# First attention of a two-layer block: the norm of its output by split squares, ones products, Ln and Exp

## The edit

The norm is computed another way, and the order of all pieces of the stage is a new one.

- `take_out` makes three passes for each half: the square as fp32r high part `sq_hi`; o with bias and gain in one (`gain` holds g x sqrt(128) x 256 and its product with bo); and the full square, in place in the PSUM bank.
- `low_squares` on DVE subtracts the high part from the bank and gives `sq_lo`.
- `sum_squares` on PE, now for each half, multiplies a 128 x 128 matrix of ones with `sq_hi` and `sq_lo`, 512 columns each, into the same bank. The sum over the channels then stands on all partitions, so no spreading is needed.
- `log_norm` and `invert_norm` on ACT apply Ln and Exp(-0.5 x) in place in the bank. `scale_out` takes the smaller of the bank and a constant, and multiplies by o.
- `floor_norm`, `inverse_norm` and `spread_norms` go. The SCALE of the reference moves from `invert_k` into `copy_vo`.
- `less_max` is cut into `max_q` and `less_max`, `invert_sum` into `sum_q` and `invert_sum`, each with a tick of its own.
- Exp and Ln stand in one table set, loaded by hand at the start; a set with tanh is loaded ahead of the first tanh.
- The batch has 128 ticks where it had 32, and every number of the table is new. `mix_heads` and `make_out` wait for the other half's `scale_out` than before, as the banks of the halves are now read by it the other way round. `see_x1` waits for its own previous one.

```
-TICKS = 4
+TICKS = 16
 AT = {
...
-    "max_k2": -48, "scale_out1": 63, "max_k3": -39, "invert_k": 4, "row_stats": -33, "see_x1": 75, "scale_out0": 59,
+    "max_k2": -141, "scale_out1": 268, "max_k3": -111, "invert_k": 119, "row_stats": -165, "see_x1": 440,
...
             def mix_heads(i):
...
-                done(pe, o_scaled, 2 * (i - 1))
+                done(pe, o_scaled, 2 * (i - 1) + 1)
...
-            def sum_squares(i):
-                done(pe, o_taken, 2 * i + 1)
-                for t in range(KT):
-                    mm = nc.tensor.matmul(o_bank[1][:, t:t + 1], sq[:, t * P:(t + 1) * P], ones[:, 0:1], start=True, stop=True)
-                mm.then_inc(n_ready, 1)
-            def spread_norms(i, half):
-                done(pe, n_powed, i)
-                for t in range(KT // 2):
-                    at = half * (KT // 2) + t
-                    mm = nc.tensor.transpose(o_bank[half][:, t * P:(t + 1) * P], n_inv[:, at:at + 1].to_broadcast([P, P]),
-                                             ident[:, :])
-                mm.then_inc(n_spread, 1)
+            def sum_squares(i, half):
+                done(pe, sq_split, 2 * i + half)
+                nc.tensor.matmul(o_bank[1 - half][:, :], ones[:, :], sq_hi[:, half * HALF:(half + 1) * HALF], start=True,
+                                 stop=False)
+                nc.tensor.matmul(o_bank[1 - half][:, :], ones[:, :], sq_lo[:, :], start=False,
+                                 stop=True).then_inc(sq_summed, 1)
...
             def take_out(i, half):
                 done(act, out_made, 2 * i + half)
+                done(act, sq_summed, 2 * (i - 1) + half)
...
-                nc.scalar.activation(sq[:, half * HALF:(half + 1) * HALF], o_bank[1 - half][:, :], ACT.Square, bias=bo[:, :])
-                nc.scalar.activation(o_sb[i % 2][:, half * HALF:(half + 1) * HALF], o_bank[1 - half][:, :], ACT.Identity,
-                                     bias=bo[:, :]).then_inc(o_taken, 1)
+                bank = o_bank[1 - half][:, :]
+                nc.scalar.activation(sq_hi[:, half * HALF:(half + 1) * HALF], bank, ACT.Square, bias=bo[:, :])
+                nc.scalar.activation(o_sb[i % 2][:, half * HALF:(half + 1) * HALF], bank, ACT.Identity,
+                                     bias=gain[:, 1:2], scale=gain[:, 0:1])
+                nc.scalar.activation(bank, bank, ACT.Square, bias=bo[:, :]).then_inc(o_taken, 1)
+            def log_norm(i, half):
+                done(act, sq_summed, 2 * i + half)
+                bank = o_bank[1 - half][:, :]
+                nc.scalar.activation(bank, bank, ACT.Ln, scale=NORM_SHIFT ** 2).then_inc(n_logged, 1)
+            def invert_norm(i, half):
+                done(act, n_logged, 2 * i + half)
+                bank = o_bank[1 - half][:, :]
+                nc.scalar.activation(bank, bank, ACT.Exp, scale=-0.5).then_inc(n_inverted, 1)
...
-            def less_max(n):
+            def max_q(n):
                 done(dve, q_ready, 2 * n + 1)
                 qv = q_wide[:, :].rearrange("p (h d) -> p h d", d=D0)
                 nc.vector.tensor_reduce(q_neg[n % 2][:, :], qv, AX.X, ALU.max, negate=True).then_inc(q_maxed, 1)
+
+            def less_max(n):
+                qv = q_wide[:, :].rearrange("p (h d) -> p h d", d=D0)
                 done(dve, q_maxed, n)
...
-                nc.vector.reciprocal(k_inv[:, :], k_sum[i % NKS][:, :]).then_inc(k_summed, 1)
-                done(dve, k_summed, i)
-                nc.vector.tensor_scalar(k_inv[:, :], k_inv[:, :], float(D0) ** -0.5, None, ALU.mult).then_inc(k_inverted, 1)
+                nc.vector.reciprocal(k_inv[:, :], k_sum[i % NKS][:, :]).then_inc(k_inverted, 1)
...
+            def low_squares(i, half):
+                done(dve, o_taken, 2 * i + half)
+                done(dve, sq_summed, 2 * i + half - 1)
+                nc.vector.tensor_tensor(sq_lo[:, :], o_bank[1 - half][:, :],
+                                        sq_hi[:, half * HALF:(half + 1) * HALF].bitcast(F32),
+                                        ALU.subtract).then_inc(sq_split, 1)
...
-                nc.vector.scalar_tensor_tensor(o, o, g_scaled[:, :], o_bank[half][:, :], ALU.mult, ALU.mult).then_inc(o_scaled, 1)
+                done(dve, n_inverted, 2 * i + half)
+                nc.vector.scalar_tensor_tensor(o, o_bank[1 - half][:, :], 1e12 / NORM_SHIFT, o, ALU.min, ALU.mult).then_inc(o_scaled, 1)
```

More of the change, by code:

```diff
@@ L103, in make_identity @@
                             pattern=[[-1, P]], channel_multiplier=1).then_inc(made, 1)
-TICKS = 4
+TICKS = 16
 TILE, PAIR, BATCH = TICKS, 2 * TICKS, KT * TICKS
-EVERY = {"norm_q": PAIR, "low_q": TILE, "turn_q": TILE, "add_to_c": TILE, "make_q": PAIR, "copy_q": TILE, "exp_q": PAIR, "invert_sum": PAIR, "less_max": PAIR}
+EVERY = {"norm_q": PAIR, "low_q": TILE, "turn_q": TILE, "add_to_c": TILE, "make_q": PAIR, "copy_q": TILE, "exp_q": PAIR, "sum_q": PAIR, "invert_sum": PAIR, "max_q": PAIR, "less_max": PAIR}
@@ L118 @@
-    "make_out1": 50, "make_out0": 43, "turn_q": 13, "mix_heads": 34, "make_k3": -35, "add_to_c": 3, "make_k1": -50,
-    "spread_norms1": 67, "spread_norms0": 63, "make_k0": -57, "make_k2": -44, "make_q": -7, "sum_squares": 56,
-    "make_vo": -40, "turn_first": 62, "up_first": 74, "turn_first_query": 77, "score_first": 86,
-    "turn_first_picked": 93, "mix_first": 97, "up_first_values": 97, "make_own_kv0": 32, "make_own_kv1": 38,
-    "make_own_kv2": 56, "make_own_kv3": 76, "make_routes": 51, "make_slot_values": 52, "make_route": 53,
@@ new lines @@
+    "load_ffn": -232, "load_first_x": -237, "load_first_small": -236, "load_own_ctxT": -519, "load_wkv": -239,
+    "load_slots": -238, "store_own_kv0": -235, "store_own_kv1": -234, "store_own_kv2": -233, "store_own_kv3": -231,
+    "row_scale": -100, "norm_q": 106, "add_x": 333, "low_q": 145, "low_xn": 31, "low_ctx": -221, "low_mix": 209,
+    "scale_gain": 85, "add_first": 335, "own_scale": 334, "make_out1": 272, "make_out0": 246, "turn_q": 126,
+    "mix_heads": 209, "make_k3": -68, "add_to_c": 82, "make_k1": -120, "make_k0": -164, "make_k2": -97, "make_q": 41,
@@ new lines @@
+    "sum_squares0": 295, "sum_squares1": 308, "make_vo": -165, "turn_first": 311, "up_first": 313,
+    "turn_first_query": 315, "score_first": 316, "turn_first_picked": 318, "mix_first": 319, "up_first_values": 320,
[3 rows of a table added]
+    "scale_mix": 50, "take_out1": 125, "copy_q": -33, "exp_q": -91, "make_xn": -169, "copy_c": 36, "exp_k0": -292,
+    "exp_k3": -213, "exp_k2": -249, "high_wq": -409, "copy_vo": -51, "high_uq0": 65, "high_uq1": 158,
+    "make_first_h": 161, "high_first": 166, "copy_first_query": 170, "copy_first_queryT": 172, "load_tanh": 165,
@@ L397, in layer0_attention @@
         ident = sb("ident", [P, P])
-        ones = sb("ones", [P, P])
+        ones = sb("ones", [P, P], F32R)
         bo, g = sb("bo", [P, 1]), sb("g", [P, 1])
         vo = sb("vo", [P, H0, P])
-        g_scaled = sb("g_scaled", [P, 1])
+        gain = sb("gain", [P, 2])
         consts = sb("consts", [P, 3])
@@ L883, in _ @@
         def _(act):
+            nc.scalar.preload_act_table_set(LN_EXP)
             act.wait_ge(wk_loaded, 16)
```

92 lines of the change are left out of this document (44 added, 48 removed), and 7 rows, old and new, of the table AT.

## The program it belongs to

```
def _L0_xattn_ref(q, k, v, Wq, Wk, Wv, Wo, bo, g):      # k and v are both ctx
    qh = jnp.einsum('bcn,oc->bon', q, Wq).reshape(b, HEADS, DIM_HEAD, -1)   # 8 heads of 64
    kh = ...Wk...; vh = ...Wv...
    qh = jax.nn.softmax(qh, axis=-2) * SCALE                                 # SCALE = 64 ** -0.5
    kh = jax.nn.softmax(kh, axis=-1)
    context = jnp.einsum('bhdn,bhen->bhde', kh, vh)
    out = jnp.einsum('bhde,bhdn->bhen', context, qh)
    out = out.reshape(b, HIDDEN, -1)
    out = jnp.einsum('bcn,oc->bon', out, Wo) + bo[None, :, None]
    norm = jnp.maximum(jnp.sqrt(jnp.sum(out * out, axis=1, keepdims=True)), 1e-12)
    return out / norm * g * np.sqrt(DIM)                                     # DIM = 128
...
x = x + _L0_xattn_ref(_layernorm(x, axis=-1), ctx_4096, ctx_4096, ...)
x = x + _L0_ffn_ref(_layernorm(x, axis=-1), ...)
x = x + _L1_xattn_ref(_layernorm(x, axis=-1), ctx_4096, ctx_4096, ...)
x = x + _L1_ffn_ref(_layernorm(x, axis=-1), L1_ffn_sign, L1_ffn_scale)
```

## Baseline

| | |
|---|---|
| median of 3 executions | 1359.17 us (1358.28 to 1359.27) |
| profiled execution: span of its slowest core, core 4 | 1364.2 us |
| spans of the 8 cores in it | 1344.7 to 1364.2 us |
| median span of cores 0 to 3, of cores 4 to 7 | 1351.1, 1358.1 us |
| mean granted TensorE clock of core 4 | 0.960 of full speed |
| busy, share of the span: PE, PEld, DVE, ACT, POOL | 94%, 71%, 83%, 70%, 73% |

### Profiler output for the unedited kernel

One profiled execution on the slowest core, in us unless ns is written; L12 is line 12 of the kernel. 1 busy time (PEld: TensorE's weight loads), 2 busy tenths in 40 slices (PEclk: granted clock), 3 DMA queues, 4 the chain that ended last, 5 costly groups with the idle time before them and its releaser, 6 DMA issues. The chain is left out here.

```text
span 1364.2 us, 19506 instructions; the slowest of 8 cores (1344.7 to 1364.2 us)
## 1 busy us (share of the span) xinstructions
PE 1284.8 (94%) x6442; PEld 965.0 (71%) x6442; DVE 1132.9 (83%) x1547; ACT 956.1 (70%) x1674; POOL 1000.3 (73%) x768
## 2 busy tenths in 40 slices
PE   4899999999999999999999999999989489988899
PEld 2577777777777777777777777777668266665787
DVE  4999999999999999999999999999863477867521
ACT  4588788778788778878788778877764356766400
POOL 2589999999999999999999999999884133225300
PEclk9999999999999999999999999999999699987788
DMA  4766655555565445555556455555911510136301
GB/s 129 149 135 152 161 124 132 128 124 127 110 135 128 108 109 112 126 130 124 113 125 134 113 109 108 126 128 111 221 44 43 163 66 17 39 108 209 108 24 39
DMA packets 166760, 156.57 MB, mean 115 GB/s; under 512 B 11906, under 2 KB 145860, under 8 KB 165380
## 3 DMA queue, kind: packets, MB, share of 16 engines
q1 hardware_dynamic: 166660, 155.33, 48.1%
HBM read 78.74 MB, written 9.44 MB: 65 GB/s over the span
## 5 line engine op out<-in xcount | busy, mean ns | idle before, releaser
L676 POOL TENSOR_TENSOR a_q_T_lo<-a_q_T_raw,a_q_T_hi 128x512 fp32r<-128x512 f32 x256 | 329.4, 1287 | 52.9 <-ACT a_q_T_raw L989 52.9
L759 PE MATMUL a_qT_and_c<-a_k_expT,a_ctxT 128*128 128x512 f32 x512 | 265.5, 600 | 3.5 <-issue 2.9
L668 POOL TENSOR_TENSOR a_q_sm<-a_q_sm,a_q_inv 128x1024 f32<-128x1024 f32 x128 | 243.9, 1905 | 8.0 <-DVE a_q_inv L1153 8.0
L988 ACT CAST a_q_T_hi<-a_qT_and_c 128x512 fp32r<-128x512 f32 x256 | 150.0, 586 | 94.6 <-PE a_qT_and_c L767 91.8
L767 PEld LDWEIGHTS a_qT_and_c<-a_ident,a_q_sm 128*128 128x128 f32 x1024 | 125.8, 144 | 67.0 <-issue 57.8
L974 ACT ACTIVATE a_k_exp<-a_k_bank,a_k_neg 128x1024 f32<-128x1024 f32 x126 | 141.5, 1123 | 42.9 <-DVE a_k_neg L1129 42.9
L1129 DVE TENSOR_REDUCE a_k_neg<-a_k_bank 128x1 f32<-128x1024 f32 x126 | 150.2, 1192 | 19.1 <-PE a_k_bank L95 19.1
L1149 DVE TENSOR_REDUCE a_q_sum<-a_q_sm 128x16 f32<-128x1024 f32 x128 | 153.8, 1201 | 13.1 <-ACT a_q_sm L979 13.1
L1143 DVE TENSOR_TENSOR a_q_sm<-a_q_wide,a_q_neg 128x1024 f32<-128x1024 f32 x128 | 156.7, 1224 | 4.4
L1140 DVE TENSOR_REDUCE a_q_neg<-a_q_wide 128x16 f32<-128x1024 f32 x128 | 150.6, 1176 | 10.4 <-PE a_q_wide L95 10.4
L767 PE MATMUL a_qT_and_c<-a_ident,a_q_sm 128*128 128x128 f32 x1024 | 155.6, 275 | 2.0 <-ACT a_q_T_raw L989 2.0
(11 more groups left out here) (287 smaller groups left out, 2935.5 us busy)
## 6 DMA issues: line engine op xcount, KB each, us to landing
a_k_expT<-a_k_blocks SPq DMA_DIRECT2D x512, 128.0 KB, 3.2
a_ctx_raw<-in_ctx_dram SPq DMA_DIRECT2D x32, 512.0 KB, 7.3
a_x<-in_x_dram SPq DMA_DIRECT2D x32, 512.0 KB, 6.4
a_ctxT<-in_ctx_T_dram SPq DMA_DIRECT2D x32, 512.0 KB, 4.7
b_wq_raw<-in_L_xattn_Wq_dram SPq DMA_DIRECT2D x8, 512.0 KB, 10.0
wo_raw<-in_L_xattn_Wo_dram SPq DMA_DIRECT2D x4, 1024.0 KB, 11.8
sign_raw<-in_L_ffn_sign_dram SPq DMA_DIRECT2D x4, 1024.0 KB, 13.4
x_scratch<-a_o SPq DMA_DIRECT2D x4, 512.0 KB, 2.8
```

Source lines behind the costliest of these rows:

```text
L668: nc.gpsimd.tensor_tensor(sm, sm, q_inv[n % 2][:, :].unsqueeze(2).to_broadcast([P, 2 * H0, D0]), ALU.mult).then_inc(q_normed, 1)
L676: nc.gpsimd.tensor_tensor(lo, raw, hi.bitcast(F32), ALU.subtract).then_inc(q_low, 1)
L759: nc.tensor.matmul(c_bank[:, :], ctxT[i % 2][:, m], k_expT[i % 2][:, m], start=(m == 0), stop=(m == KT - 1)).then_inc(c_step, 1)
```

## Measured

Run time went down by 3.1%.

The changed kernel takes **1317.73 us** (median of four executions, three of them between 1316.80 and 1317.86) against 1358.72 for the kernel before: ratio 0.9694, 95% interval 0.9677 to 0.9710, 41 us faster. The forecast was 1315.0 with a range from 1304 to 1341. The kernel before, run again beside runs 1 to 4 and 9 to 12, took 1358.6 to 1359.3 us.

A forecast was written before the change was run, and what follows sets the result against it. PE was taken as the bound, DVE 5% behind; the period falls from 30.78 to 29.3 us over 31 steps, 45.9 less, with 2 more at the stage's end: 1359.2 - 44 = 1315 us, range 1304 to 1341.

The forecast's parts named there:

- PE bounds, with 29.12 us: PE per batch: 30.78 less 1.70 for sum products and 0.88 for transposes, plus 0.92 for four ones products.
- DVE, 29.36 us: DVE per batch: 29.88 - 0.90 - 0.08 + 1.26 - 0.80, level with PE.
- The two reliefs: DVE per batch: k_inv scaling moved into vo, -0.90 us; q pieces set apart, -0.80 us.
- the 29.88 of before: DVE's work and unavoidable gaps per batch in the old kernel: period 30.78 less 0.90 us of three waits.
- The period of 29.3: Steady distance between mix_heads, taken 0.18 us over PE's sum for waits between nearly full engines.
- ACT, 28.4 us: ACT per batch: 24.65 plus 3.75 us for Square, Ln, Exp and a scale pointer; hidden, 0.9 us left.
- The loop from make_out1 to mix_heads: Path through the o banks: needs some 5.3 us, covered by 6.4 us of PE products, so it closes.
- The end of the stage, +2: Last batch through FFN start: own key and value pieces before turning h cost 2 us, from -3 to +10.
- That setting the q pieces apart gains nothing: First rival: DVE order saves nothing, DVE bounds at 30.16 us a batch, 1342 us; chance 0.22.
- That three nearly full engines hold each other up: Second rival: waits of about 1.4 us a batch keep the period at 30.7, 1359 us; chance 0.06.
- ACT as the bound: Third rival: six PSUM passes at 1.07 us make ACT's period 31.3, 1377 us, slower; chance 0.08.
- The change does what it says: Counter to the last rival, that the change fails its purpose; only the order could fail, counted under the second rival.

The follow-up runs named there:

- run 1: Changed kernel with the q pieces together again on DVE (maximum directly before its subtraction, sum before its reciprocal): 1324.2 us, ratio 0.9743 to the kernel before.
- run 2: Changed kernel with the scaling of k_inv back on DVE, once a batch, vo copied unscaled: 1327.8 us, ratio 0.9768 to the kernel before.
- run 3: Changed kernel with both the q pieces together and the k_inv scaling back on DVE: 1349.2 us, ratio 0.9954 to the kernel before.
- run 4: Kernel before with DVE's relief alone (vo takes the k_inv scaling, q pieces set apart), old norms: 1357.9 us, ratio 0.9986.
- run 9: Changed kernel with make_vo moved behind three of the first k pieces on PE: 1315.3 us.
- run 10: Run 9's kernel with the second attention's context loads ahead of SP's last shuffle and ACT's first roundings of those weights and contexts later: 1302.3 us.
- run 11: Run 10's kernel without the low part of the squares (no in-place Square, no subtraction, one ones product per half): 1287.9 us.
- run 12: Run 10's kernel with wqT's rounding and low part put behind the first context's rounding and first k maximum: 1300.0 us.
- run 5: Changed kernel with two more ones products ahead of each pair in sum_squares, four a batch: steady batch 30.03 us against 29.11, no total time given.
- run 7: Changed kernel without the second (low part) ones product of each half: steady batch 28.69 us against 29.11, no total time given.
- run 6: Changed kernel with take_out's Square and Identity done twice per half, four more ACT passes: steady batch 30.17 us against 29.11, no total time given.

## Looking back

### Why the forecast came out right, and where it missed

- **PE bounds, with 29.12 us**: shown (29.11; runs 5 and 7 move it by 0.23 and 0.21 us a product). The eight sum products and eight transposes went at their start-to-start price, the four new products came at theirs.
- **DVE, 29.36 us: 1.1 too high.** It has 28.3 (runs 1 to 3). The two reliefs were priced a little low, if at all: 1.70, against 1.71 by the waits of run 4 and 1.03 + 0.84 by the starts in run 3. low_squares costs 0.57 to 0.59 from start to start instead of 0.63, and scale_out, which was left unchanged, 0.57 in its new form instead of 0.63; that is 0.2. Most of the rest lies in the 29.88 of before, from which only the three large waits had been taken, not the small ones and not the overlap lost behind each.
- **The period of 29.3**: this is the step that was off. 0.18 us had been put on PE's sum for waits between two engines taken to be level. They are 0.8 us apart, and nothing is left on top.
- **ACT, 28.4 us**: 27.65 by its waits, or less. It stayed hidden. Pushed 2.48 us up it sets the pace, together with PE (run 6). The loop from make_out1 to mix_heads closed, in run 6 too with 1.2 us more in it.
- **The start, not priced: +4.7 us.** Missed. The new order on PE puts make_vo, with its wait for the slowest of its loads, first. It was there to be read in the order of the change, beside the time at which those loads land.
- **The end of the stage, +2: inside its range, the mechanism only in part.** Measured +3.4 on core 1, and -1.1 in the last two distances, where -3.0 was expected. The prediction compared the moved pieces of PE and DVE, and the own keys and values behind the last batch do show there. It left out SP and ACT: a load moved behind the last shuffle, while its first use kept its place. ACT's wait of 10.6 us raised PE's idle in the last distance from 4.8 to 10.9 us; that the distance grew by 0.8 us only comes from the 24 products that left it. Some 10 us of the possible gain were lost there (run 10).
- **Rivals.** That setting the q pieces apart gains nothing is refuted by run 1 (6 us, and 1.03 us a batch of work on DVE). That three nearly full engines hold each other up: no trace of it in the changed kernel, whose steady batches are equal to 0.01 us; with ACT fuller still some 0.3 us of it show (run 6). ACT as the bound: 1.5 us a batch away. The change does what it says.
- **The misses cancel.** On core 1 the forecast's parts were -42.9, -3.0 and +2, and the trace has -47.7, -1.1 and +3.4, with +4.7 at the start and +2.0 in the rest: 4.8 us more gain in the steady batches, 10 less elsewhere. The medians differ by 41.0 us, 3 less than forecast; 1317.7 against 1315.0 owes its closeness partly to that.

### What to carry to other kernels

In this pipeline with a fixed order PE, where it was full, set the batch to within 0.03 us of its sum of distances between starts (29.11 for 29.12, 30.03 for 30.04, 28.69 for 28.66), and the next engine cost nothing while its own sum lay 0.4 to 0.8 us below (run 7 and the changed kernel): relieve the bound and its neighbour together. With ACT pushed past PE (run 6) some 0.3 us of waits came on top, so the sum is a floor and not a promise. When you take an engine's work from a trace, add up from each start to the next in a run where it doesn't wait; taking the long waits off the period leaves too much. When a planner has written the order anew, read the first and the last batch apart from the middle, on every queue: look for each piece that waits for a load and ask what stands behind it and when the load was issued. Price an instruction by the start of the next, and set independent ones between a result and its use.
